# The experts' rows of five panels: 32 full tiles first, what is left over joined to the tiles of the next two panels

**Profiler page.** How to read it: one execution, slowest core, us unless ns; L and a number is a source line. 1 busy time by engine, 2 the same in 40 slices (tenths; PEclk the granted TensorE clock), 3 DMA queues, 4 the chain that set the end, 5 groups by cost and what they waited for, 6 DMA issues and landing times.

```text
span 688.2 us, 17177 instructions
## 1 busy us (share of the span) xinstructions
PE 615.7 (89%) x5932; PEld 529.7 (77%) x5932; DVE 567.1 (82%) x1441; ACT 463.6 (67%) x738; POOL 291.5 (42%) x411
## 2 busy tenths in 40 slices
PE   3648899999999999795999999999999989999980
PEld 2637788888888888694788888888888877778860
DVE  5899988998988987899988878797989887657493
ACT  2979878777786884359876665756667456655641
POOL 3721344343443410220031136455474527777772
PEclk9969999999999999998999999999999999999995
DMA  9976777989989810000060041003100226351445
GB/s 165 102 78 60 78 64 77 102 77 92 76 80 96 75 22 0 0 2 18 1 79 17 1 118 52 21 28 93 33 24 9 63 67 152 107 136 60 146 146 167
DMA packets 48946, 47.87 MB, mean 70 GB/s; under 512 B 7493, under 2 KB 42133, under 8 KB 48885
## 3 DMA queue, kind: packets, MB, share of 16 engines
q0 software_dynamic: 22464, 25.08, 32.3%
q1 hardware_dynamic: 25078, 20.18, 12.3%
q10 hardware_dynamic: 1344, 1.84, 1.0%
HBM read 84.74 MB, written 12.66 MB: 142 GB/s over the span
## 4 chain that ended last, share of the span: by engine, by line
PE 65%; DVE 9%; POOL 8%; issue 7%; DMA 5%; ACT 4%; SPq 1%; POOLq 0%; DVEq 0%; ACTq 0%
PE PS L1394 57%; POOL ys L1741 7%; PE PS L1799 2%; DMA raw<-in_adj 2%; PE PS L870 2%; PE PS L1825 1%; ACT work L272 1%; DVE work L1217 1%; DVE V L1224 1%; DMA X<-in_x 1%; DVE work L1252 1%; PE PS L1421 1%; DVE X L982 1%; DVE turned L237 1%; DVE work L264 1%
## 5 line engine op out<-in xcount | busy, mean ns | idle before, releaser
L1394 PE MATMUL PS<-V,work 128*128 128x258 f16 x4048 | 456.6, 274 | 22.9 <-DVE work L1257 13.2
L1394 PEld LDWEIGHTS PS<-V,work 128*128 128x128 fp8e4 x4048 | 393.2, 98 | 84.4 <-issue 30.3
L272 ACT ACTIVATE work<-s_row,s_big 128x512 uint8<-128x512 f32 (+1 forms) x270 | 213.3, 861 | 75.0 <-DVE work L1252 65.6
L264 DVE TENSOR_SCALAR work<-s_row,neg_s 128x512 uint8<-128x512 f32 (+1 forms) x242 | 139.2, 576 | 0.0
L1252 DVE TENSOR_TENSOR work<-mask,work 128x512 uint32<-128x512 uint32 x128 | 88.4, 691 | 52.2 <-PE PS L1394 38.5
L228 POOL DMA_DIRECT2D raw<-in_adj x128 | 70.9, 559 | 108.2 <-DVE turned L237 88.6
L1274 DVE TENSOR_TENSOR work<-mask,work 128x512 uint32<-128x512 uint32 x126 | 91.5, 726 | 0.1
L1595 POOL TENSOR_TENSOR work<-work 128x258 f32<-128x258 f32 x56 | 45.6, 825 | 71.3 <-ACT work L1439 67.9
L602 POOL DMA_INDIRECT xs<-mask x56 | 61.3, 1095 | 29.1 <-issue 15.2
L1439 ACT ACTIVATE work<-PS,AC 128x258 f32<-128x258 f32 x128 | 52.0, 474 | 25.6 <-PE PS L1394 21.7
L246 ACT ACTIVATE mask<-turned 128x2048 uint16 (+2 forms) x36 | 61.6, 1713 | 9.8 <-DVE turned L237 9.8
(11 more groups left out here) (228 smaller groups left out, 572.8 us busy)
## 6 DMA issues: line engine op xcount, KB each, us to landing
raw<-in_adj POOLq DMA_DIRECT2D x128, 128.0 KB, 6.3
mask<-xs SPq DMA_DIRECT2D x70, 64.5 KB, 1.9
s_row<-s_rows SPq DMA_DIRECT2D x14, 256.0 KB, 3.7
V<-ys SPq DMA_DIRECT2D x7, 512.0 KB, 5.7
X<-in_x SPq DMA_DIRECT2D x8, 256.0 KB, 5.0
mask<-in_L_ffn_W SPq DMA_DIRECT2D x2, 1024.0 KB
out_x<-X ACTq DMA_DIRECT2D x28, 64.0 KB
xs<-raw SPq DMA_DIRECT2D x2, 516.0 KB
```

What stands on the lines that cost most here:

```text
L264: last = nc.vector.tensor_scalar(gate8[j % 2][:, :, s], s1_row[:, w % 2, :], neg_s2[:, SUB * j + s:SUB * j + s + 1], float(ONE_BYTE), ALU. ...
L272: last = nc.scalar.activation(gate8[j % 2][:, :, s], s1_row[:, w % 2, :], ACT.Relu, scale=BIG, bias=s2_big[:, SUB * j + s:SUB * j + s + 1])
L1394: last = nc.tensor.matmul(acc(ib, m), lhs[:, s, ib * P:ib * P + P], V[m][:, SUB * j + s, :], start=(j == 0 and s == 0), stop=(j == PANELS ...
```

**Starting point.**

| what | value |
|---|---|
| median of three runs | 689.7 us (689.39 to 690.12) |
| the profiled execution | 689.89 us, span 688.2 us, 17177 instructions |
| busy share of the span | PE 89%, DVE 82%, ACT 67%, POOL 42% |
| 620 to 670 us, busy in each 10 us | POOL 7.56 or 7.57; PE 10.00, 9.76, 10.00, 9.97, 7.99; granted clock 1.00 |
| L1741, result tiles sent by POOL | 70, of them 67 after 580 us: mean 963 and 987 ns |
| L1993, adding a panel's results | eight instructions of 345 ns |
| last second-layer matmul of PE (L1825) | 671.4 us |

**Reference program.**

```python
x = x + _L0_gnn_ref(_layernorm(x), adj, L0_gnn_W, L0_gnn_a)     # x is 4096 x 128, adj 4096 x 4096
x = x + _L0_ffn_ref(_layernorm(x)[None], L0_ffn_weight, L0_ffn_bias)[0]
x = x + _L1_gnn_ref(_layernorm(x), adj, L1_gnn_W, L1_gnn_a)
x = x + _L1_ffn_ref(_layernorm(x)[None], ...)[0]

def _L1_ffn_ref(x, Wg, bg, bias, W1, b1, W2, b2):               # 8 experts, hidden width 256, two per token
    gate_logits = x_flat @ Wg + bg + bias
    topk_vals, topk_idx = jax.lax.top_k(gate_logits, TOP_K)
    topk_w = jax.nn.softmax(topk_vals, axis=-1)
    combine = (jax.nn.one_hot(topk_idx, NUM_EXPERTS) * topk_w[..., None]).sum(axis=1)
    h = jax.nn.relu(jnp.einsum('td,edh->teh', x_flat, W1) + b1)
    y = jnp.einsum('teh,ehd->ted', h, W2) + b2
    return jnp.einsum('ted,te->td', y, combine)
```

**Change tried.** The rows of all seven sorted panels now share one area for each expert. From what panels 0 to 4 left there, the first part takes 32 tiles that are full. The other part has 31 tiles, in 16 segments: first what the first part left over, expert by expert up to the tile in which its rows end, then the rest. So there are 63 tiles in 16 groups, where there were 70 in 18, and 24 units. No padding has to be written before the first part is read. The table of the second part is longer (16 segments instead of 8 experts) and is spread over the units 4, 5, 6, 7 and -1. Five dense units now follow unit 7 in one run. Panels 0 to 4 are read back when groups 0 to 11 have been sent, and three of them are added after the last unit.

```diff
 PARTS = ((0, 0), (0, 1), (1, 0))
 ROW = 2 * F + 2
 LAST_F = F - 1
 FIRST = PANELS - 3
-PART_PANELS = (range(FIRST), range(FIRST, PANELS - 1))
-PART_TOKENS = tuple(len(r) * PW for r in PART_PANELS)
-PART_TILES = tuple(2 * len(r) * SUB + E - 1 for r in PART_PANELS)
+ROUTED = PANELS - 1
+PART_PANELS = (range(FIRST), range(FIRST, ROUTED))
+ALL_TILES = 2 * ROUTED * SUB + E - 1
+TAKEN = 2 * FIRST * SUB - E
+PART_TILES = (TAKEN, ALL_TILES - TAKEN)
+MIXED = 2 * FIRST * SUB + E - 1 - TAKEN
 PART_GROUPS = tuple((n + SUB - 1) // SUB for n in PART_TILES)
-PART_ROWS = tuple(E * (n + P) + E * P for n in PART_TOKENS)
-PART_BASE = (0, PART_ROWS[0])
+EXPERT_ROWS = ROUTED * PW + P
+ALL_ROWS = E * EXPERT_ROWS + E * P
 TILE_BASE = (0, SUB * PART_GROUPS[0])
 SLOT_TILES = SUB * sum(PART_GROUPS)
 ROWS_KEPT = 3
 SLOT_GROUPS = sum(PART_GROUPS)
 GROUPS_FIRST = PART_GROUPS[0]
-
-A_BACK = (21, 22, 23, 24, 25)
-UNITS = (0, 1, 2, 3, 4, 5, 6, 7, -1, 8, -2, 9, -3, 10, -4, 11, 12, 13, -5, 14, 15, -6, 16, 17, -7, -8)
+GROUPS_MIXED = GROUPS_FIRST + (MIXED + SUB - 1) // SUB
+A_BACK = (22, 23)
+UNITS = (0, 1, 2, 3, 4, 5, 6, 7, -1, -2, -3, -4, -5, 8, 9, 10, 11, -6, 12, 13, 14, -7, 15, -8)
 @dataclass
...
             nc.scalar.copy(flat(rank), src).then_inc(ranks_in, 1)
         def place(dve, v):
-            part = int(v >= FIRST)
             dve.wait_ge(ranks_in, v + 1)
-            here = next_row_of[:, part]
-            route_link(nc.vector.tensor_tensor(at_row, rank[:, 0:SUB], next_row_of[:, part:part + 1, :]
+            route_link(nc.vector.tensor_tensor(at_row, rank[:, 0:SUB], next_row_of.rearrange("p (o e) -> p o e", o=1)
                                                .to_broadcast((P, SUB, E)), ALU.add))
-            grown = nc.vector.tensor_tensor(here, here, rank[:, SUB], ALU.add)
-            if v == PART_PANELS[part].stop - 1:
+            grown = nc.vector.tensor_tensor(next_row_of, next_row_of, rank[:, SUB], ALU.add)
+            if v in (FIRST - 1, ROUTED - 1):
                 route_link(grown)
-                nc.vector.tensor_copy(end_i[:, part], here).then_inc(ends_ready, 1)
+            if v == ROUTED - 1:
+                nc.vector.tensor_copy(end_i, next_row_of).then_inc(ends_ready, 1)
             route_link(nc.vector.tensor_tensor(at_hot.rearrange("p k s e -> p k (s e)"),
                                                hot.rearrange("p k s e -> p k (s e)"),
                                                at_row.rearrange("p (o s) e -> p o (s e)", o=1)
...
-        def pad_experts(sp, part):
-
-            sp.wait_ge(ends_ready, part + 1)
+        def pad_experts(sp):
+            sp.wait_ge(ends_ready, 1)
             _, rows = nc.values_load_multi_w_load_instructions(
-                end_i[0:1, part], engines=(nc.sync.engine,), min_val=0, max_val=sum(PART_ROWS) - P,
+                end_i[0:1], engines=(nc.sync.engine,), min_val=0, max_val=ALL_ROWS - P,
                 skip_runtime_bounds_check_because="counted on the chip")
             for e in range(E):
                 sp.dma_start(xs[bass.ds(rows[e], P), :], zeros).then_inc(padded, 16)
-        def tile_table(part, link):
...
+        def count_tiles(into, counts, most, link):
+            link(nc.vector.tensor_tensor(more[:, :, 0:most], per_tile(counts).to_broadcast((P, E, most)),
+                                         per_expert(iota_m[:, 0:most]).to_broadcast((P, E, most)), ALU.is_gt))
+            link(nc.vector.tensor_reduce(into, more[:, :, 0:most], AX.X, ALU.add))
...
+        def full_table(link):
+            n = TAKEN
+            cols = slice(0, n)
+                link(nc.vector.tensor_tensor(count_e, next_row_of, first_row, ALU.subtract))
+                link(nc.vector.tensor_scalar(above_e, count_e, 1.0 - P, None, ALU.add))
+                count_tiles(tiles_e, above_e, FIRST * SUB, link)
+                link(nc.vector.scalar_tensor_tensor(upto[:, 0:E, 0:E], order16[:, 0:E, 0:E], 0.0,
+                                                    per_expert(tiles_e).to_broadcast((P, E, E)), ALU.is_ge, ALU.mult))
+                link(nc.vector.tensor_reduce(tiles_to[:, 0:E], upto[:, 0:E, 0:E], AX.X, ALU.add))
+                link(nc.vector.tensor_tensor(past[:, 0:n, 0:E], per_tile(iota_t[:, 0:n]).to_broadcast((P, n, E)),
+                                             per_expert(tiles_to[:, 0:E]).to_broadcast((P, n, E)), ALU.is_ge))
+                link(nc.vector.tensor_reduce(expert_f[:, cols], past[:, 0:n, 0:E], AX.X, ALU.add))
+                link(nc.vector.tensor_tensor(past_n[:, 0:n, 0:E], past[:, 0:n, 0:E],
+                                             per_expert(tiles_e).to_broadcast((P, n, E)), ALU.mult))
+                tile_columns(cols)
+                link(nc.vector.tensor_reduce(place_f[:, cols], past_n[:, 0:n, 0:E], AX.X, ALU.add))
...
+        def left_over(link):
+            cols = slice(0, TAKEN)
+            count_tiles(seg_start[:, E:2 * E], count_e, FIRST * SUB, link)
+            link(nc.vector.tensor_tensor(above_e, tiles_to[:, 0:E], tiles_e, ALU.subtract))
+            nc.vector.tensor_scalar(above_e, above_e, float(TAKEN), None, ALU.min)
+            link(nc.vector.tensor_scalar(tiles_to[:, 0:E], tiles_to[:, 0:E], float(TAKEN), None, ALU.min))
+            link(nc.vector.tensor_tensor(seg_start[:, 0:E], tiles_to[:, 0:E], above_e, ALU.subtract))
+            nc.vector.tensor_tensor(seg_tiles[:, 0:E], seg_start[:, E:2 * E], seg_start[:, 0:E], ALU.subtract)
+            nc.vector.tensor_scalar(keep_i[:, cols].bitcast(I32), expert_f[:, cols], 0.0, -1.0, ALU.mult, ALU.add)
+            link(nc.vector.tensor_scalar(spill_i[:, cols], expert_f[:, cols], 0.0, None, ALU.mult))
+        def rest_table(link):
+            n = PART_TILES[1]
+            cols = slice(TILE_BASE[1], TILE_BASE[1] + n)
+            shape = (P, n, 2 * E)
+            def tiles_of_experts():
+                link(nc.vector.tensor_tensor(seg_rows[:, 0:E], next_row_of, first_row, ALU.subtract))
+                nc.vector.tensor_copy(seg_rows[:, E:2 * E], seg_rows[:, 0:E])
+                count_tiles(tiles_e, seg_rows[:, 0:E], ROUTED * SUB, link)
+                link(nc.vector.tensor_tensor(seg_tiles[:, E:2 * E], tiles_e, seg_start[:, E:2 * E], ALU.subtract))
+                link(nc.vector.scalar_tensor_tensor(upto, order16, 0.0, per_expert(seg_tiles)
+                                                    .to_broadcast((P, 2 * E, 2 * E)), ALU.is_ge, ALU.mult))
+                link(nc.vector.tensor_reduce(tiles_to, upto, AX.X, ALU.add))
+            def experts_of_tiles():
+                link(nc.vector.tensor_tensor(past[:, 0:n], per_tile(iota_t[:, 0:n]).to_broadcast(shape),
+                                             per_expert(tiles_to).to_broadcast(shape), ALU.is_ge))
+                link(nc.vector.tensor_reduce(segment_f, past[:, 0:n], AX.X, ALU.add))
+                link(nc.vector.tensor_scalar(expert_f[:, cols], segment_f, float(E), -float(E), ALU.is_ge, ALU.mult))
+                link(nc.vector.tensor_tensor(expert_f[:, cols], expert_f[:, cols], segment_f, ALU.add))
+                tile_columns(cols)
+            def places():
+                link(nc.vector.tensor_tensor(past_n[:, 0:n], past[:, 0:n], per_expert(seg_tiles).to_broadcast(shape),
+                                             ALU.mult))
+                link(nc.vector.tensor_reduce(place_f[:, cols], past_n[:, 0:n], AX.X, ALU.add))
+                nc.vector.tensor_tensor(past[:, 0:n], per_tile(segment_f).to_broadcast(shape),
+                                        per_expert(iota_16).to_broadcast(shape), ALU.is_equal)
+                link(nc.vector.tensor_tensor(place_f[:, cols], iota_t[:, 0:n], place_f[:, cols], ALU.subtract))
+            def rows():
+                link(nc.vector.tensor_tensor(past_n[:, 0:n], past[:, 0:n], per_expert(seg_start).to_broadcast(shape),
+                                             ALU.mult))
+                link(nc.vector.tensor_reduce(start_f, past_n[:, 0:n], AX.X, ALU.add))
+                link(nc.vector.tensor_tensor(place_f[:, cols], place_f[:, cols], start_f, ALU.add))
+                link(nc.vector.scalar_tensor_tensor(row_i[:, cols], place_f[:, cols], float(P), row_f[:, cols],
+                                                    ALU.mult, ALU.add))
+                nc.vector.sem_inc(table_ready, 1)
+            def ends():
+                link(nc.vector.tensor_tensor(past[:, 0:n], past[:, 0:n], per_expert(seg_rows).to_broadcast(shape),
+                                             ALU.mult))
+                link(nc.vector.tensor_reduce(left_f[:, cols], past[:, 0:n], AX.X, ALU.add))
+                link(nc.vector.scalar_tensor_tensor(left_f[:, cols], place_f[:, cols], -float(P), left_f[:, cols],
+                                                    ALU.mult, ALU.add))
+                link(nc.vector.tensor_scalar(keep_f[:, cols], left_f[:, cols], lane, None, ALU.is_gt))
```

(114 more changed lines are left out.)

**Predicted.** POOL's sends were taken to set the end, with PE about even: seven sends fewer save 8.8 us, some 4 us go to idling, so POOL ends 4 to 5 us earlier. Expected 685.2 us, range 682.3 to 688.3.

**Outcome.** The edit cost 0.83% of the run time.

The kernel with the change takes 695.75 us (694.52 to 696.6), the kernel before 689.91 us in the same runs: a ratio of 1.0083, with 95% interval 1.007 to 1.0097. It is 5.8 us slower, where 4.5 us less was forecast.

What follows compares the result with a forecast made beforehand.

Steps and rivals of the forecast that it cites:

- POOL, at 1.26 us a tile, sets the end, and seven sends fewer are worth 8.8 us there: Experts' stage: POOL sends result tiles without pause from 601.4 to 674.4 us; seven fewer save 8.8 us on POOL.
- PE reaches the five dense units at 604.1 us, as before: PE after unit 7: the run of five dense units was put at 604.1 us.
- A group takes 4.2 us, and the end of PE comes near 665 to 668 us: PE in the experts' stage: 4.2 us per group of four tiles, ending near 665 to 668 instead of 671.4 us.
- 3.6 us were reckoned: PE's run of five dense units: 3.6 us each, lasting from 604.1 until 622 us.
- POOL idles some 4 us ahead of group 8 and ends near 670 us: POOL finishes group 7 near 626.6 us, idles some 4 us, then sends 31 tiles in 39 us, until 670 us.
- as forecast (631): Group 8's results: expected at about 631 us, after its own 4.2 us and as much for its second layer's unit.
- The second part's rows do not delay PE, though their loading starts near 608 us: Second part's row loading: starts near 608 instead of 603.2 us, 0.68 us a tile; PE wants the first near 618.
- The three panels that are added after the last unit fit in, or cost 1 to 3 us: Kernel's end: adds of 8 x 0.345 us per panel, ACT's stores 0.48 us each; fits before last panel lands or costs 1-3 us.
- strongest way to the other side: Longer table and late rows hold PE at group 8 some 12 us more, giving about 693 us; chance of slower 0.07.

**Why the prediction was wrong.**

The forecast was 685.2 us, 4.5 us less than before, with a chance of 0.85 for faster; the measured time is 695.75 us. The main cause is the place of one small table in memory. The table of column numbers, from which PE loads four registers for a coming group in the middle of a unit's second layer, was shifted to 8 bytes past a multiple of 16 by two new tables of 31 words ahead of it. Each load so took 1.02 us in the median instead of 0.33 us. With that table and the table of row numbers put at a multiple of 64 bytes, and nothing else changed, the new kernel took 688.59 us; with the two shifted by 8 bytes in the old kernel, the old kernel took 695.60 us instead of 689.73. With the column table alone put back the new kernel took 688.80 us, so that nearly all of the 7.2 us comes from PE's loads.

Point by point:

- *POOL, at 1.26 us a tile, sets the end, and seven sends fewer are worth 8.8 us there.* The pace was right, and so was the number of sends. But POOL was no longer what the end waited for: PE was slower, and POOL idled 6.49 us ahead of group 8 and 3.61 us ahead of group 12, where only some 4 us ahead of group 8 were forecast.
- *PE reaches the five dense units at 604.1 us, as before.* This is the step that failed. It took the first eight groups' time from the kernel before, since their work and their order are the same, and left out what an instruction costs when its data lie elsewhere. The term for this was nothing, and it measured about 0.7 us a load. PE reached the dense units at 609.35 us. With the tables moved back it reached them at 604.62 us.
- *A group takes 4.2 us, and the end of PE comes near 665 to 668 us.* The 4.2 us were read from a unit of a group that has a dense unit's second layer in it. Groups that follow each other take more: with the tables moved back, units 9, 10 and 11 began 4.9 and 5.0 us apart (624.27, 629.19, 634.15 us), while the five dense units took 15.7 us, 3.1 us each where 3.6 us were reckoned. A dense unit and a group thus take about 8 us in runs of their own kind; in the kernel before, where they took turns, the two together took 6.3 to 7.8 us. So PE gains less than the seven tiles it saves: its end moved from 671.4 to 668.3 us. That the order is the reason is read from these traces; no run kept the tiles and changed the order alone. With the tables moved back the chain has six second-layer matmuls in 0.33 or 0.34 us between dense units and in 0.34 to 0.56 us in a run of groups; why was not tried.
- *POOL idles some 4 us ahead of group 8 and ends near 670 us.* With the tables moved back it idled 3.95 us there and, which was not foreseen, 2.10 us later; its last send began at 670.64 us. So the mechanism, POOL idling once for want of group 8, held in part once the loads were short. That group 8's first send came at 630.92 us, as forecast (631), was partly luck: the dense units ended 1.6 us earlier than reckoned, at 620.35 instead of 622 us, and the groups behind them took longer.
- *The second part's rows do not delay PE, though their loading starts near 608 us.* It started at 613.80 us, and at 608.37 us with the tables moved back, and in neither trace does PE wait for these rows. With SP's loads alone left slow the time differed by 0.2 us, less than the spread of the runs.
- *The three panels that are added after the last unit fit in, or cost 1 to 3 us.* They cost 2.6 us: with their adding left out, the kernel with moved tables took 686.02 us. The forecast named the cost but did not put it into the sum. ACT issues the stores in order, ahead of weighting the last panel, so a panel that DVE adds late delays the last one.

Together: 695.75 us less 7.2 for the loads and 2.6 for the late adding is about 686.0 us, 0.8 us above the forecast; in this closeness too the two errors on PE's units, the quicker dense units and the slower groups, partly cancel. The forecast's strongest way to the other side had PE late at group 8, with 693 us, but by the longer table and late rows, which was not what held PE; its time came near by luck.

**What to carry to other kernels.**

When a change adds or resizes a buffer, the buffers behind it move, and instructions that were not edited may become slower; compare the duration of each untouched kind of instruction in the two traces before looking at the new ones. A table from which PE loads four registers at a time was quick to load here where each four began at a multiple of 16 bytes, so such a table should be kept there by a filler or by standing first. A saving on the engine that sets the end is worth only what the next engine leaves of it, and a unit's cost has to be read from a unit with the same neighbours.

**What the runs showed of the hardware that was not expected.**

- A load of four 4-byte registers had a median of 334 ns on PE (328 to 537) and 307 ns on SP (299 to 509) where the table and hence each four began at a multiple of 16 bytes, counted in their buffer. Where it began 8 bytes past one, it took 997 to 1,202 ns on PE and 866 to 1,117 ns on SP. Other offsets were not tried. A load of three values, at the end of a part, took 766 to 938 ns on PE and 667 to 797 ns on SP at either place, so the start of the table did not help it. This would fit one access for an even four and one for each value otherwise, but no run shows it from inside.
- The Trainium skill, in "Runtime: NRT & Kernel Launch", section "Instruction fetch mechanics", puts loads of registers from HBM at about 200 ns for each register, even in bulk. The Trainium skill's page "DMA: Bandwidth & Descriptors", section "Latency and other measured facts", gives a `tensor_load` a floor of about 600 ns. The loads here are from SBUF: the shifted table comes near to the first (1,018 ns for four is 255 ns each), and the table at a multiple of 16 meets neither, with 334 ns for all four.
- The pause is short in the busy count: PE is busy for 88% of the span after and 89% before. It shows in the chain as "issue", 0.79 to 1.04 us in nine of the units (0.13 to 0.33 us before), and in the line of the load itself.
